# First image's preparation spread over five engines, its factors and rotation by matmul, and projection and expert pieces in column tiles

**Trace summary.** One profiled execution on the slowest core, in us unless ns is written; L12 is line 12 of the kernel. 1 busy time (PEld: TensorE's weight loads), 2 busy tenths in 40 slices (PEclk: granted clock), 3 DMA queues, 4 the chain that ended last, 5 costly groups with the idle time before them and its releaser, 6 DMA issues.

```text
span 4888.3 us, 104483 instructions
## 1 busy us (share of the span) xinstructions
PE 4618.2 (94%) x42394; PEld 2300.0 (47%) x42394; DVE 1202.6 (25%) x2773; ACT 4599.4 (94%) x5018; POOL 53.9 (1%) x76
## 2 busy tenths in 40 slices
PE   4799999999999999999999999999999999999994
PEld 3444444544445444444444444444444544444442
DVE  6103101333012420135011440124301243001304
ACT  0799999999999999999999999999999999999992
POOL 0000000000000000000000000000000000000000
PEclk9999999999999999999999999999999999999996
DMA  4324323433333432442334432342332442333112
GB/s 141 69 61 93 67 36 63 104 90 48 64 67 101 89 51 46 97 101 58 64 57 102 92 62 47 70 105 77 61 64 58 111 88 37 57 65 75 31 35 65
DMA packets 133860, 350.77 MB, mean 72 GB/s; under 512 B 22157, under 2 KB 94496, under 8 KB 119584
## 3 DMA queue, kind: packets, MB, share of 16 engines
q1 hardware_dynamic: 133328, 343.66, 34.2%
HBM read 224.79 MB, written 118.78 MB: 70 GB/s over the span
## 4 chain that ended last, share of the span: by engine, by line
PE 47%; ACT 40%; issue 9%; DVE 3%; DMA 1%; SPq 0%; DVEq 0%; ACTq 0%
ACT E L653 40%; PE PO L1139 23%; PE S L1116 17%; PE PO L1060 1%; PE PO L1063 1%; PE PO L1040 1%; PE PO L1033 1%; PE PO L1030 1%; DVE QB L771 0%; DVE PARTS L786 0%; DVE QSH L780 0%; DVE QB L781 0%; DVE QB L779 0%; DMA XNT<-rows_scratch 0%; DVE PARTS L784 0%
## 5 line engine op out<-in xcount | busy, mean ns | idle before, releaser
L653 ACT ACTIVATE E<-S 128x1008 f32<-128x1008 f32 x4992 | 4593.0, 1041 | 183.1 <-PE S L1116 163.3
L1139 PE MATMUL PO<-E,VX 128*32 128x393 f32 (+4 forms) x27136 | 2468.5, 481 | 0.0
L1116 PE MATMUL S<-QA,KA 50*128 50x504 f32 (+28 forms) x13120 | 2000.8, 392 | 131.6 <-ACT E L653 69.5
L1116 PEld LDWEIGHTS S<-QA,KA 50*128 50x128 f32 x13120 | 1202.8, 183 | 1377.5 <-ACT E L653 1173.1
L1139 PEld LDWEIGHTS PO<-E,VX 128*32 128x32 f32 x27136 | 789.3, 108 | 966.5 <-issue 477.5
L906 DVE COPY OB<-PO 128x393 f32<-128x393 f32 x128 | 72.5, 567 | 1071.8 <-PE PO L1139 1067.0
L1040 PE MATMUL PO<-XNT,WQK 51*128 51x224 f32 x448 | 133.0, 386 | 30.5 <-DVE QB L771 30.1
L757 DVE TENSOR_TENSOR VRES<-PO,BV 128x512 f32<-128x512 f32 (+1 forms) x56 | 35.4, 634 | 491.7 <-PE PO L1033 491.7
L735 DVE COPY H<-PO 128x512 f32<-128x512 f32 (+1 forms) x56 | 35.5, 634 | 483.1 <-PE PO L1030 482.7
L899 DVE SCALAR_TENSOR_TENSOR VRES<-PO,gcol,VRES 128x512 f32<-128x512 f32 (+1 forms) x56 | 38.6, 693 | 466.2 <-PE PO L1063 466.1
L771 DVE TENSOR_SCALAR QB<-PO,BQK 128x448 f32<-128x448 f32 (+1 forms) x112 | 76.6, 684 | 304.2 <-PE PO L1040 300.6
(11 more groups left out here) (97 smaller groups left out, 939.4 us busy)
## 6 DMA issues: line engine op xcount, KB each, us to landing
QA<-qk_scratch SPq DMA_DIRECT2D x384, 196.1 KB
KA<-qk_scratch SPq DMA_DIRECT2D x384, 196.1 KB
qk_scratch<-PARTS SPq DMA_DIRECT2D x96, 448.0 KB, 3.0
o_scratch<-OB SPq DMA_DIRECT2D x128, 196.5 KB, 2.1
v_scratch<-VRES SPq DMA_DIRECT2D x32, 400.0 KB, 2.4
VH<-v_scratch SPq DMA_DIRECT2D x64, 200.0 KB, 2.9
DX<-r_scratch SPq DMA_DIRECT2D x48, 196.5 KB
XN<-o_scratch SPq DMA_DIRECT2D x48, 196.5 KB
```

The costliest lines, as they stand in the source:

```text
L653: nc.scalar.activation(E[:, at:at + UW].rearrange("p (n w) -> p n w", w=BW), S[u % SLOTS][:, :, 0:BW], ACT.Exp, scale=SCALE).then_inc(prob ...
L1116: last = nc.tensor.matmul(S[u % SLOTS][0:r, n, at:at + w], KA[par][rows_, kt * P:kt * P + r].bitcast(F32R), QA[par][rows_, q0:q0 + w].bitc ...
L1139: last = nc.tensor.matmul(PO[half][32 * j:32 * j + 32, to:to + c1 - c0], VX[par][0:r, kt, :], E[0:r, c0 % EW:c0 % EW + c1 - c0], start=kt ...
```

**Old kernel.**

| what | value |
|---|---|
| time, median of 3 runs | 4889.69 us (4888.59 to 4890.28) |
| profiled execution, its own time | 4890.11 us |
| span of its trace | 4888.3 us |
| TensorE (PE) busy | 4618.2 us, 94% |
| ScalarE (ACT) busy | 4599.4 us, 94% |
| VectorE (DVE) busy | 1202.6 us, 25% |
| GpSimd (POOL) busy | 53.9 us, 1% |
| costliest group: exponentials, 4992 of 1041 ns | 4593.0 us |

**Computes.**

```python
h = concat([cls_tok, cls, patches @ W.T + b])              # (8, 3138, 128)
q, k, v = split_heads(layernorm(h) @ Wqkv.T + bqkv)
q, k = rope(q), rope(k)       # even: e*cos - o*sin, odd: e*sin + o*cos
a = softmax(q @ k.T * 16**-0.5) @ v
h = h + a @ Wproj.T + bproj
z = layernorm(h)
scores = softmax(mean(z, axis=1) @ Wg + bg); e = argmax(scores)
h = h + scores[e] * (z @ We[e] + be[e])
```

**Change tried.** For image 0 the first part is written anew. The pixels are loaded twice (partitions 0 to 50 and 64 to 114), and the embedding alternates between the two row tiles. ScalarE copies the embedding out of PSUM, and VectorE takes the statistics. The row of factors stays on the chip: 25 small matmuls against columns of the identity spread it over 51 partitions of PSUM, and VectorE multiplies from there. The values' matmuls lie between them. For queries and keys TensorE forms two products, one with the weights and one with the weights' neighbouring columns swapped (in the other row tile, on a copy of the inputs that ScalarE makes); VectorE adds the bias to the first and multiplies by the cosine, ScalarE adds the bias to the second, GpSimd multiplies that by the sine, and VectorE adds the two and splits the sum. The score bound is worked out beside this, no longer ahead of it. For all images, projection and expert matmuls are cut into four of 32 output rows. The other images' first part is as before.

```diff
 (sync)
-            for dst, src, arrived in ((WE[:], io["w_embed"], early_in), (WROW, io["w_row"], early_in),
...
+            sp.dma_start(WE[0:FK, :], io["w_embed"]).then_inc(embed_in, 16)
+            sp.dma_start(XS2[0:3, :], io["indicators"]).then_inc(embed_in, 16)
+            sp.dma_start(XS2[3:FK, :], io["pixels"][0]).then_inc(embed_in, 16)
+            sp.dma_start(WE[TILE:TILE + FK, :], io["w_embed"]).then_inc(embed_in, 16)
...
-            store_rows(0)
-            load_rows(0)
+            sp.wait_ge(h_copied, NG)
             store_h(0)
 (gpsimd)
+            for i in range(2 * NC):
+                x, w = CHUNKS[i % NC]
+                pool.wait_ge(side_ready, i + 1)
+                nc.gpsimd.tensor_tensor(turned_side(i), turned_side(i), SIN[:, x:x + w], ALU.mult).then_inc(side_turned, 1)
 (scalar)
+            for g, (t, n) in enumerate(GROUPS):
+                r = LAST if g == NG - 1 else P
+                act.wait_ge(a_issued, g + 1)
+                nc.scalar.activation(H[0:r, 4 * g:4 * g + n, :],
+                                     EMBED_PS[g % 4][0:r, 0:n * C].rearrange("p (t c) -> p t c", c=C),
+                                     ACT.Copy).then_inc(h_copied, 1)
...
+            for g in range(NG):
+                x, y = 4 * g * P, min(N, 4 * g * P + 4 * P)
+                act.wait_ge(xs_ready, g + 1)
+                nc.scalar.activation(XR2[:, x:y], XR[:, x:y], ACT.Copy).then_inc(xs_copied, 1)
+            for i in range(2 * NC):
+                side = i // NC
+                act.wait_ge(a_issued, 2 * NG + 1 + i + 1)
+                if i >= 3:
+                    act.wait_ge(parts_ready, i - 2)
+                nc.scalar.activation(turned_side(i), S[i % 3][:, 1, 0:CHUNKS[i % NC][1]], ACT.Identity,
+                                     bias=BQK[:, 2 + side:3 + side]).then_inc(side_ready, 1)
 (vector)
+            def first_scale(g):
+                x, w = 4 * g * P, min(N - 4 * g * P, 4 * P)
+                dve.wait_ge(spread, g + 1)
+                nc.vector.tensor_tensor(XR[:, x:x + w], XS[:, x:x + w], SPREAD_PS[g % 2][:, 0:w], ALU.mult
+                                        ).then_inc(xs_ready, 1)
...
+            for i in range(2 * NC + 1):
+                if i < 2 * NC:
+                    side, (x, w) = i // NC, CHUNKS[i % NC]
+                    dve.wait_ge(a_issued, 2 * NG + 1 + i + 1)
+                    if i >= 3:
+                        dve.wait_ge(parts_ready, i - 2)
+                    nc.vector.scalar_tensor_tensor(near_side(i), S[i % 3][:, 0, 0:w], BQK[:, side:side + 1],
+                                                   COS[:, x:x + w], ALU.add, ALU.mult).then_inc(a_drained, 1)
+                if i > 0:
...
+                    dve.wait_ge(side_turned, j + 1)
+                    ac.link(nc.vector.tensor_tensor(near, near, turned_side(j), ALU.add), 0)
+                    ac.link(nc.vector.tensor_scalar(hi.bitcast(U32), near.bitcast(U32), TOP12, None, ALU.bitwise_and), 0)
+                    nc.vector.tensor_tensor(lo, near, hi, ALU.subtract).then_inc(parts_ready, 1)
 (tensor)
-                        if kind == "project":
-                            last = nc.tensor.matmul(bank[0:r, at:at + C], NUM[:, t * P:t * P + r], WP[:],
-                                                    start=True, stop=True)
-                        else:
-                            last = nc.tensor.matmul(bank[0:r, at:at + C], XNT[:, t * P:t * P + r], WS[:],
+                        src, w = (NUM, WP) if kind == "project" else (XNT, WS)
+
+                        for y in range(0, r, 32):
+                            m = min(32, r - y)
+                            last = nc.tensor.matmul(bank[y:y + m, at:at + C], src[:, t * P + y:t * P + y + m], w[:],
                                                     start=True, stop=True)
...
+            def first_embedding(g, part):
+
+                t, x, w = 4 * g + part, (XS, XS2)[g % 2], (WE[0:FK, :], WE[TILE:TILE + FK, :])[g % 2]
+                last = nc.tensor.matmul(EMBED_PS[g % 4][0:rows_of(t), part * C:part * C + C], x[:, t * P:t * P + rows_of(t)],
+                                        w, start=True, stop=True)
...
+            def spread_row(t):
+
+                g = t // 4
+                last = nc.tensor.matmul(SPREAD_PS[g % 2][:, (t % 4) * P:(t % 4) * P + P],
+                                        ident[TILE:TILE + NT, TILE + t:TILE + t + 1].to_broadcast([NT, FK]), RT,
+                                        start=True, stop=True)
...
+            for t in range(8):
+                spread_row(t)
+            pe.wait_ge(folded, 7)
+            for g in range(NG):
+                if g >= 2:
+                    pe.wait_ge(a_drained, NG + 1 + g - 1)
+                for part in range(GROUPS[g][1]):
+                    before_piece(0, NG + 1 + g, PO[g % 2], part)
+                    if 4 * g + 8 + part < NT:
+                        spread_row(4 * g + 8 + part)
+            pe.wait_ge(xs_copied, NG)
+            pe.wait_ge(bound_step, 8)
+            for i in range(2 * NC):
...
+                nc.tensor.matmul(S[i % 3][:, 0, 0:w], WQK[0:FK, side, :], XR[:, x:x + w], start=True, stop=True)
+                nc.tensor.matmul(S[i % 3][:, 1, 0:w], WX[side], XR2[:, x:x + w], start=True, stop=True).then_inc(a_issued, 1)
```

More of the change, by code:

```diff
@@ L142 @@
 AGG_STEPS = 16
+A_STEPS = 1 + AGG_STEPS + 2 * NC * 4
 C_STEPS = 1 + 1 + AGG_STEPS + 3 + 1 + 2
@@ L213, in sem @@
             return ctx.enter_context(nc.semaphore(name))
-        WE = sb("WE", [3 + FEAT, C])
+        WE = sb("WE", [TILE + FK, C])
         WQK = sb("WQK", [C, 2, C])
-        BQK = sb("BQK", [C, 2])
+        BQK = sb("BQK", [C, 4])
         WV = sb("WV", [C, C])
@@ L245, in vit_tower @@
         XR = XNT[0:FK, :]
+        XS2, XR2 = DX[TILE:TILE + FK, :], XNT[TILE:TILE + FK, :]
         VRES = sb("VRES", [P, NT * C])
@@ L257, in vit_tower @@
         QSH = sb("QSH", [C, CMAX])
-        RT = QB[0:NT, 0:P]
         MXC = sb("MXC", [P, NMAX])
@@ L287, in vit_tower, with turned_side, near_side @@
         PO = [ctx.enter_context(nc.psum_tensor(f"PO{i}", [P, 512], F32)) for i in range(2)]
+        RT = QB[TILE:TILE + NT, 0:P]
+        WX = [WS[TILE:TILE + FK, :], gb[TILE:TILE + FK, :]]
+        EMBED_PS = [PO[0][:, :], PO[1][:, :], S[2][:, 0, :], S[2][:, 1, :]]
+        WECT_PS, FOLD_PS, ROWS_PS, BOUND_PS = S[0][:, 0, 0:FK], S[1][0:FK, 0, 0:3 * C], S[0][0:NT, 1, 0:P], S[1][0:1, 1, :]
+        SPREAD_PS = [S[0][0:FK, 0, :], S[2][0:FK, 1, :]]
+        def turned_side(i):
+            return E[:, CMAX * (i % 3):CMAX * (i % 3) + CHUNKS[i % NC][1]]
+        def near_side(i):
+            return E[:, CMAX * (3 + i % 3):CMAX * (3 + i % 3) + CHUNKS[i % NC][1]]
+        embed_in = sem("embed_in")
         early_in = sem("early_in")
@@ L308, in vit_tower @@
         xs_ready = sem("xs_ready")
+        h_copied = sem("h_copied")
+        spread = sem("spread")
+        xs_copied = sem("xs_copied")
+        side_ready = sem("side_ready")
+        side_turned = sem("side_turned")
         parts_ready = sem("parts_ready")
@@ L368, in _ @@
             load_pixels(0)
-            for dst, src, arrived in ((WE[:], io["w_embed"], early_in), (WROW, io["w_row"], early_in),
-                             (BQK[:], io["b_qk"], early_in), (HSUM[:], io["head_sum"], early_in),
-                             (ident[:], io["ident"], early_in), (WV[:], io["w_v"], early_in),
+            sp.dma_start(WE[0:FK, :], io["w_embed"]).then_inc(embed_in, 16)
+            sp.dma_start(XS2[0:3, :], io["indicators"]).then_inc(embed_in, 16)
+            sp.dma_start(XS2[3:FK, :], io["pixels"][0]).then_inc(embed_in, 16)
+            sp.dma_start(WE[TILE:TILE + FK, :], io["w_embed"]).then_inc(embed_in, 16)
+            for dst, src, arrived in ((ident[:], io["ident"], embed_in), (WROW, io["w_row"], early_in),
+                             (BQK[:, 0:2], io["b_qk"], early_in), (BQK[0:C:2, 2:4], io["b_qk"][1:C:2, :], early_in),
+                             (BQK[1:C:2, 2:4], io["b_qk"][0:C:2, :], early_in), (HSUM[:], io["head_sum"], early_in),
+                             (WV[:], io["w_v"], early_in),
                              (BV[:], io["b_v"].partition_broadcast(P), early_in), (WQK[:], io["w_qk"], early_in),
@@ L383, in _ @@
                          VRES[:, 0:GH * SHIFT_ROWS * NSH // P]).then_inc(shift_zeroed, 16)
-            sp.wait_ge(bound_step, 10)
-            needed = sp.value_load(flag[0:1, 0:1], min_val=0, max_val=1)
             def paced(g, u):
@@ L519, in store_out @@
                 sp.dma_start(out[c, P * (NT - 1):N, :], H1[0:LAST, NT - 1, :]).then_inc(out_stored, 16)
-            store_rows(0)
-            load_rows(0)
+            sp.sem_inc(rows_stored, 16)
+            sp.sem_inc(rows_in, 16)
+            sp.wait_ge(h_copied, NG)
             store_h(0)
@@ L532, in _ @@
             store_parts(0, 1)
+            sp.wait_ge(bound_step, 10)
```

(115 more changed lines are left out.)

**After the run.** The kernel now needs 1.3% less time.

| | before | after |
|---|---|---|
| time, median of 4 runs each | 4889.68 us | 4827.55 us (4827.34 to 4828.47) |
| ratio, 95% interval | | 0.9873 (0.9858 to 0.9887) |
| profiled execution, its span | 4888.3 us | 4825.9 us |
| first scores issued | 145.40 us | 123.42 us |
| first to last exponential, by their starts | 4644.5 us | 4603.9 us |

The kernel became 62.1 us faster, where 45 were forecast; 4827.55 us lies 1.5 us under the range. And the gain sits elsewhere: 22.0 us come from the start, where 41 were expected, and 40.6 us from the attention part, where 4 were expected.

The account below looks back on a forecast made before the run. ScalarE was taken to set the pace once attention begins, and a single chain of waits before it. About 41 us off the start and 4 from the pieces took 4889.7 to 4845 us, 8 times in 10 between 4829 and 4865.

Parts of the forecast that it names:

- Column-tiled pieces shorten weight loads only: Projection and expert matmuls in all images: shorter weight loads but unchanged streaming, half a microsecond an image, 4 us in all.
- What runs beside the exponentials can return at most about 7 us an image: Attention: ScalarE is busy 574.0 of 581 us an image, so work beside it can return at most about 7 us.
- Spreading the factors by matmuls, in place of a trip to DRAM, saves about 10 us: Start, image 0: dropping the DRAM trip (load 11.94 us) for matmuls costing one or two us of start-up saves about 10.
- The embedding gains about 9 us: Start, image 0: embedding begins near 12 us instead of 17.43, two row tiles halve its 12 us; about 9 us.
- A chunk of queries or keys falls from 4.32 to 2.4 to 2.6 us on VectorE, and GpSimd keeps up: Start, image 0: VectorE sheds passes; fourteen chunks give about 24 us, less 1 or 2 for filling the pipeline.
- the prediction's lesser danger: Start, queries and keys: GpSimd's product and VectorE hold each other up, a chunk stays at 3.5 us, total 4858 us.
- A fourfold instruction count could delay scores by 7 us an image: Projection and expert pieces delay scores 7 us in each of seven images; total about 4895 us; chance of slower 0.03.

**Why the prediction was right in direction and wrong in size and place.**

The kernel went from 4889.68 to 4827.55 us. The main cause is the one that the prediction priced at 4 us: cutting projection and expert matmuls into four of 32 output rows. With that cut alone undone the kernel took 4865.96 us, so it is worth 38 us; the whole new start is worth the other 24.

- **Column-tiled pieces shorten weight loads only, worth half a microsecond an image, 4 us in all.** This step failed, by a factor of about ten: 38 us over seven images are 5.5 us each. What the sum put at nothing is the handover to the matmuls behind the piece. A whole tile of 128 by 128 stands between score products of 50 rows by 128 columns and value products of 128 by 32 and agrees with neither; the value products' weight loads began only 0.42 us after its matmuls, and a piece in their own shape lets them begin after 0.14 us. The piece fell from 0.42 to 0.35 us on the chain of waits, the values behind it from 1.45 to 1.32. Of these 0.20 us about 0.11 a tile, over 50 tiles an image, reached the time. That the agreement of shapes is what pays, two runs show: two pieces of 64 rows, which shorten the piece nearly as much (0.37 us), kept 8 of the 38 us, and the value pieces of the first part, cut from 51 by 128 to 51 by 32, lost 12 us, since whole they agreed with the score products (50 by 128) ahead of them and cut with nothing. The Trainium skill, TensorEngine Tiling (Array Packing), section Key Properties, has the rule in a line: "Mode switching requires drain: Changing tiling mode (not just tile) drains the TensorE". These runs agree: on the chain of waits the change of shape behind a piece cost the value products 0.13 us.
- **What runs beside the exponentials can return at most about 7 us an image.** The measured 5.7 us fits, but by luck, since the reading was unsound. ScalarE's 574 busy us of 581 looked like saturation, yet 625 exponentials of 1041 ns are 650 us: their records overlap, and so busy time can hide short waits. The stretches of attention for one head that hold no piece at all (the first three of the last image) took 70.5 us, eight of them 564, against 582.7 for a whole image; by that the room was about 18 us.
- **Spreading the factors by matmuls, in place of a trip to DRAM, saves about 10 us.** This step failed too, and took most from the forecast gain of the start: it cost 3.5 us instead. With the trip put back and the spreading left out the kernel took 4824.04 us instead of 4827.55. The trip was 13 us long, as read; but the 25 spreading matmuls (25 rows by 51 columns) did not run beside the values (51 by 128) in the other row tile, as the sum assumed. They took turns, 1.31 us a pair where a value alone takes 0.47. In turns of four the kernel took 4821.81 us; with the spreading matmuls widened to the values' shape, which is more arithmetic, a pair took 0.43 us and the kernel 4810.25, so that spreading does save 13.8 us against the trip where the shapes agree. It is the same cause as above, with the other sign.
- **The embedding gains about 9 us, by an earlier start and by two row tiles side by side.** Right in mechanism: two row tiles of one shape nearly halve its matmuls (8 tiles in 2.08 us, where they took 3.54). Its two terms, 5.4 us for the start and 6 for the halving, add up to 11 and not 9, and it gained about 6.6: the last of its loads, the identity behind the doubled pixels, landed only at 15.43 us, so the first matmul began at 15.57 instead of 12, and embedding with statistics fell by 4.8 us.
- **A chunk of queries or keys falls from 4.32 to 2.4 to 2.6 us on VectorE, and GpSimd keeps up.** Nearly right in sum: the stage gained 19.3 us where 22 to 23 were forecast. GpSimd kept up, though its product took 1.24 us, twice the copy of 0.64 by which it was judged. But a chunk takes about 3.0 us, because the bitwise AND that splits off the high part went from 408 to 976 ns. In the changed kernel's timeline an AND that runs while GpSimd is idle, at 89.08 us, takes 0.39 us, and the next one, begun during GpSimd's product, 1.05:

```profile
89.08 0.39 DVE L1045 TENSOR_SCALAR PARTS<-E 128x448 uint32<-128x448 uint32 x1
...
90.94 1.16 POOL L654 TENSOR_TENSOR E<-E,SIN 128x448 f32<-128x448 f32 x1 [3.30 <-ACT E L693]
...
91.29 1.05 DVE L1045 TENSOR_SCALAR PARTS<-E 128x448 uint32<-128x448 uint32 x1
```

  All fourteen go one way or the other: 0.39 or 0.40 us for the three with GpSimd idle, 1.05 to 1.21 for the eleven begun during a product, each ending soon after it. So the prediction's lesser danger, that GpSimd and VectorE hold each other up, came half true. The Trainium skill, GPSIMD Engine Reference, section Specifications, says that the two share their SBUF interfaces; the trace agrees with that. No kernel without GpSimd's product was run, so its price in the total is not measured.
- **A fourfold instruction count could delay scores by 7 us an image.** It did not: the four matmuls with their loads took less time than the one.

Two errors of opposite sign, 19 us too much for the start and about 35 us too little for the attention, made the total look nearly right; that nearness was luck.

**What to carry to other kernels.**

Before pricing a small matmul that stands between others, write down the tile shape (rows by columns) of its neighbours: in these runs pieces of one shape handed over early and ran side by side, and pieces of two shapes took turns. Choose the cut so that a piece agrees with the neighbour on one side, even if it means more instructions or idle rows, and leave alone a piece that already agrees. And a busy share near one is no proof of saturation where records overlap: compare with the time of a stretch in which the suspected work is absent.

**What the runs showed of the hardware that was not expected.**

- A matmul of 25 rows by 51 columns beside one of 51 by 128 in the other row tile: 1.31 us a pair at a granted clock of 0.50. Padded to 51 by 128: 0.43 us a pair at the same clock, and about 0.21 at 1.00.
- Four matmuls of 32 output rows in place of one of 128 took 0.35 us on the chain instead of 0.42, and saved another 0.13 us in the value products behind them; two of 64 saved 0.05 us and nothing behind.
- A bitwise AND of 128x448 on VectorE took 0.39 us with GpSimd idle and 1.05 to 1.21 us when it began during GpSimd's product. The add ahead of it, which began before the product, stayed at 0.62 us; the subtraction behind it, 0.63 us otherwise, took 1.43 the one time that it began during a product, and 0.82 begun during a copy on GpSimd.
